# Moving TensorE's operands to one residue of 512 bytes in SBUF

### Which function is being tuned?

```python
# block 1: one of 4 matrices C[e] (512 x 512), chosen by the token's id, used three times
h = layernorm(x)
y = (silu(h @ C[e].T) * (h @ C[e].T)) @ C[e].T
x = x + tanh(g_xattn) * y
# block 2: two of 6 experts by the mean of the sequence; hidden width 352
h = layernorm(x)
p = softmax(h.mean(axis=1) @ gate_W.T); pick the best 2, normalise
x = x + tanh(g_ffn) * sum(p_k * (gelu(h @ W1[k] + b1[k]) @ W2[k] + b2[k]))
```

### Which lines change?

The tensors that TensorE reads (the weights `w_*`, `h`, `hT_*`, `a`, `aT_*`, the identities, `ones`) are allocated first, one behind another, and all have a size that is a multiple of 512 bytes. Then comes the region that holds `ctx_hi`, `ctx_lo` and what is laid over it; in it `x1_even`, whose 8224 bytes are 32 more than a multiple of 512, goes from the first to the last place. Before, the weights lay 32 bytes behind a multiple of 512 as counted from `ctx_hi`, `h`, `hT_*`, `a` and `aT_*` 64 bytes. The rows of the first weights behind the first 128 columns keep their pitch of 224 floats, 896 bytes (`REST`). Some small tables of the routing now lie inside `w_raw[0]`, before the weights arrive there. `part_of` writes the same ranges of the weights in another form. No instruction is added or removed.

```diff
-    W1N = KD * F2
+    REST = F2 - P
+    W1N = KD * P + KD * REST
...
+        w_raw = [sb(f"w_raw{s}", [P, WN]) for s in range(2)]
+        w_hi = [sb(f"w_hi{s}", [P, WN], FP32R) for s in range(2)]
+        w_lo = [sb(f"w_lo{s}", [P, WN], FP32R) for s in range(2)]
+        h = sb("h", [P, D])
+        hT_hi = sb("hT_hi", [P, KD, P], FP32R)
+        hT_lo = sb("hT_lo", [P, KD, P], FP32R)
+        a = sb("a", [P, F1])
+        aT_hi = sb("aT_hi", [P, KF1, P], FP32R)
+        aT_lo = sb("aT_lo", [P, KF1, P], FP32R)
+        ident = sb("ident", [P, P])
+        neg_ident = sb("neg_ident", [P, P], FP32R)
+        ones = sb("ones", [P, P])
+        act_last = sb("act_last", [P, S])
+
         X1B = TT * DS
         CTX = E * KD * F1 * 4
-        FIRST = [X1B * 4, TT * D * 4, 2 * S * 4, KD * S * 4, KD * S * 4]
+        FIRST = [TT * D * 4, 2 * S * 4, KD * S * 4, KD * S * 4, X1B * 4]
         region = (nc.sbuf_base + 31) // 32 * 32
         sb("region", [P, (2 * CTX + sum(FIRST)) // 4])
...
+        def part_of(tensor, piece):
+            if piece == 1:
+                return tensor[:, PARTS[1]].rearrange("p (k f) -> p k f", k=KD)[:, :, 0:F2 - P]
+            if piece == 0:
+                return tensor[:, PARTS[0]].rearrange("p (k f) -> p k f", k=KD)
+            return tensor[:, PARTS[2]]
...
+        used = [IDC * 2 * TILES // 2]
+
+        def table(*shape):
+            start = used[0]
+            used[0] = start + math.prod(shape)
+            assert used[0] <= WN - D
+            flat = w_raw[0][:, start:used[0]]
+            if len(shape) == 1:
+                return flat
+            return flat.rearrange("p (a b) -> p a b", b=shape[1])
+
+        col_i = table(P).bitcast(I32)
...
+        least = table(E + 1, IDC)
+        member = table(E, IDC)
...
             def split_low(b, s, piece):
                 dve.wait_ge(hi_done[s], len(PARTS) * b + piece + 1)
-                place = PARTS[piece]
-                dve.tensor_tensor(w_lo[s][:, place], w_raw[s][:, place], w_hi[s][:, place].bitcast(FP32),
+                dve.tensor_tensor(part_of(w_lo[s], piece), part_of(w_raw[s], piece), part_of(w_hi[s], piece).bitcast(FP32),
                                   ALU.subtract).then_inc(lo_done[s], 1)
...
-                        col0 = k * P if c == 0 else KD * P + k * (F2 - P) + (c - 1) * P
+                        col0 = k * P if c == 0 else KD * P + k * REST + (c - 1) * P
```

More of the change, by code:

```diff
@@ L16 @@
 from contextlib import ExitStack
+import math
 import concourse.bass as bass
@@ L132, in flamingo_kernel @@
         place = [2 * CTX + sum(FIRST[:i]) for i in range(len(FIRST))]
[L133 to L137, removed]
+        h2 = at("h2", [P, TT * D], FP32, place[0])
+        act = at("act", [P, 2, S], FP32, place[1])
+        h2T_hi0 = at("h2T_hi0", [P, KD * S], FP32R, place[2])
+        h2T_lo0 = at("h2T_lo0", [P, KD * S], FP32R, place[3])
+        x1_even = at("x1_even", [P, X1B], FP32, place[4])
         x1_odd = at("x1_odd", [P, X1B], FP32, (2 * KD + FC) * S * 4)
@@ L148, in h2T_of @@
             return ctx_hi[:, place], ctx_lo[:, place]
-        w_raw = [sb(f"w_raw{s}", [P, WN]) for s in range(2)]
-        w_hi = [sb(f"w_hi{s}", [P, WN], FP32R) for s in range(2)]
-        w_lo = [sb(f"w_lo{s}", [P, WN], FP32R) for s in range(2)]
         b1_rows = sb("b1_rows", [NE, F2])
         b1T = sb("b1T", [P, FC, NE])
-        act_last = sb("act_last", [P, S])
         a2_hi = ctx_hi[:, 2 * KD * S:(2 * KD + FC) * S].rearrange("p (c t) -> p c t", t=S)
@@ L171, in flamingo_kernel @@
         part = sb("part", [P, 1])
-        ident = sb("ident", [P, P])
-        neg_ident = sb("neg_ident", [P, P], FP32R)
         below = sb("below", [P, P], BF16)
@@ L176, in flamingo_kernel @@
         ones_h = sb("ones_h", [P, P], BF16)
-        ones = sb("ones", [P, P])
         half = sb("half", [P, 1])
@@ L182, in flamingo_kernel @@
         ids_f = sb("ids_f", [P, IDC])
-        least = sb("least", [P, E + 1, IDC])
-        member = sb("member", [P, E, IDC])
+        least = table(E + 1, IDC)
+        member = table(E, IDC)
         scan0 = sb("scan0", [P, 1 + E * IDC])
@@ L194, in flamingo_kernel @@
         base = sb("base", [P, E])
-        ranks = sb("ranks", [P, E, IDC])
+        ranks = table(E, IDC)
         rank = sb("rank", [P, IDC])
@@ L201, in flamingo_kernel @@
         own_tile = sb("own_tile", [P, IDC])
-        jump = sb("jump", [P, E, IDC])
+        jump = table(E, IDC)
         ahead = sb("ahead", [P, IDC])
@@ L212, in flamingo_kernel @@
         unused = sb("unused", [P, TILES])
-        ended = sb("ended", [P, TILES, 2 * E])
+        ended = table(TILES, 2 * E)
         te = sb("te", [P, TILES])
@@ L326, in load_experts @@
                     raw = w_raw[s]
-                    for place, width in ((PARTS[0], slice(0, P)), (PARTS[1], slice(P, F2))):
-                        sp.dma_start(raw[:, place].rearrange("p (k f) -> p k f", k=KD),
+                    for piece, width in ((0, slice(0, P)), (1, slice(P, F2))):
+                        sp.dma_start(part_of(raw, piece),
                                      w1[bass.ds(e, 1), :, width].rearrange("o (k p) f -> p (o k) f", p=P)
@@ L814, in split_high @@
                     wait_pair(sc, b - 1, s)
-                place = PARTS[piece]
-                sc.activation(w_hi[s][:, place], w_raw[s][:, place], ACT.Copy).then_inc(hi_done[s], 1)
+                sc.activation(part_of(w_hi[s], piece), part_of(w_raw[s], piece), ACT.Copy).then_inc(hi_done[s], 1)
             def gelu_of(b, s, c, e):
```

### What did one profiled run look like?

One profiled execution on the slowest core, in us unless ns is written; L12 is line 12 of the kernel. 1 busy time (PEld: TensorE's weight loads), 2 busy tenths in 40 slices (PEclk: granted clock), 3 DMA queues, 4 the chain that ended last, 5 costly groups with the idle time before them and its releaser, 6 DMA issues.

```text
span 299.0 us, 4422 instructions
## 1 busy us (share of the span) xinstructions
PE 283.6 (95%) x1390; PEld 225.7 (75%) x1390; DVE 206.1 (69%) x457; ACT 108.2 (36%) x187; POOL 65.8 (22%) x93
## 2 busy tenths in 40 slices
PE   0987999999999999999999999999999999999995
PEld 0865888888888888877776877877777787877874
DVE  7797687887788799597769555786465853846133
ACT  1583223222222325354254273435442372442010
POOL 3531144554544455333240000000000000000000
PEclk9999999999999999999999999999999999999999
DMA  6931012223235222129415009740476106630003
GB/s 216 375 118 35 0 49 94 70 72 106 74 90 202 98 70 81 61 72 320 163 46 178 0 1 282 248 141 0 153 236 220 62 2 193 193 142 0 1 0 140
DMA packets 21489, 34.44 MB, mean 115 GB/s; under 512 B 1864, under 2 KB 10062, under 8 KB 21468
## 3 DMA queue, kind: packets, MB, share of 16 engines
q1 hardware_dynamic: 18400, 24.16, 25.2%
q0 software_dynamic: 3040, 9.98, 10.2%
q10 hardware_dynamic: 28, 0.02, 0.0%
HBM read 24.97 MB, written 9.19 MB: 114 GB/s over the span
## 4 chain that ended last, share of the span: by engine, by line
PE 87%; DVE 6%; ACT 3%; DMA 2%; issue 1%; SPq 0%; ACTq 0%; DVEq 0%
PE bank L929 33%; PE bank L905 15%; PE bank L907 14%; PE bank L906 14%; PE bank L920 3%; PE bank L913 2%; DMA raw_ctx<-in_ctx 2%; PE bank L1011 2%; ACT ctx_hi L779 2%; PE bank L968 1%; DVE x_odd L685 1%; DVE w_lo L665 1%; DVE a L592 1%; PE bank L975 1%; PE bank L1020 1%
## 5 line engine op out<-in xcount | busy, mean ns | idle before, releaser
L905 PE MATMUL bank<-w_lo,ctx_hi 128*128 128x512 f32 (+1 forms) x96 | 38.5, 401 | 0.3 <-DVE ctx_lo L678 0.3
L907 PE MATMUL bank<-w_hi,ctx_lo 128*128 128x512 f32 (+1 forms) x96 | 37.9, 395 | 0.0
L906 PE MATMUL bank<-w_hi,ctx_hi 128*128 128x512 f32 (+1 forms) x96 | 37.9, 395 | 0.0
L665 DVE TENSOR_TENSOR w_lo<-w_raw,w_hi 128x512 fp32r<-128x512 f32 (+2 forms) x24 | 27.7, 1175 | 3.5 <-ACT w_hi L816 3.5
L905 PE MATMUL bank<-ctx_lo,w_hi 128*128 128x512 f32 (+1 forms) x72 | 28.8, 401 | 0.0
L906 PE MATMUL bank<-ctx_hi,w_hi 128*128 128x512 f32 (+1 forms) x72 | 28.4, 395 | 0.0
L907 PE MATMUL bank<-ctx_hi,w_lo 128*128 128x512 f32 (+1 forms) x72 | 28.4, 394 | 0.0
L677 DVE TENSOR_SCALAR ctx_hi<-act,mix 128x512 fp32r<-128x512 f32 x16 | 7.8, 487 | 28.6 <-ACT act L824 28.6
L764 ACT ACTIVATE a<-bank 128x512 f32<-128x512 f32 x19 | 11.4, 598 | 43.2 <-PE bank L929 43.2
L824 ACT ACTIVATE act<-bank,b1T 128x512 f32<-128x512 f32 x16 | 10.9, 689 | 44.3 <-PE bank L907 43.0
L759 ACT ACTIVATE aT_hi<-bank 128x512 fp32r<-128x512 f32 x18 | 10.8, 599 | 42.0 <-PE bank L920 42.0
(11 more groups left out here) (167 smaller groups left out, 559.9 us busy)
## 6 DMA issues: line engine op xcount, KB each, us to landing
raw_ctx<-in_ctx SPq DMA_DIRECT2D x4, 1024.0 KB, 9.4
w_raw<-in_L_ffn_W SPq DMA_DIRECT2D x8, 512.0 KB
w_raw<-in_L_ffn_W SPq DMA_DIRECT2D x8, 448.0 KB, 5.1
x_even<-x_scratch SPq DMA_DIRECT2D x8, 257.0 KB, 3.6
x_odd<-x_scratch SPq DMA_DIRECT2D x8, 257.0 KB, 3.3
w_raw<-in_L_ffn_W SPq DMA_DIRECT2D x8, 256.0 KB, 4.3
out<-x_even SPq DMA_DIRECT2D x8, 256.0 KB, 2.3
out<-x_odd SPq DMA_DIRECT2D x8, 256.0 KB, 2.1
```

Of the source, the lines that this page charges most:

```text
L665: dve.tensor_tensor(w_lo[s][:, place], w_raw[s][:, place], w_hi[s][:, place].bitcast(FP32), ALU.subtract).then_inc(lo_done[s], 1)
L905: pe.matmul(dst, s_hi, m_lo, start=first, stop=False)
L906: pe.matmul(dst, s_hi, m_hi, start=False, stop=False)
L907: return pe.matmul(dst, s_lo, m_hi, start=False, stop=last)
```

### What were the times without the change?

| what | value |
|---|---|
| time, median of 3 runs | 406.35 us |
| the three runs | 300.65, 570.64, 406.35 us |
| the profiled execution's own time | 300.6 us |
| its span in the profile | 299.0 us |
| TensorE's mean granted clock in it | 1.000 |
| TensorE busy | 283.6 us (95%) in 1390 matmuls |
| weight loads busy | 225.7 us (75%) |
| VectorE busy | 206.1 us (69%) |
| ScalarE busy | 108.2 us (36%) |
| GpSimd busy | 65.8 us (22%) |

### What happened to the run time?

Run time went down by 1.0%.

The changed kernel takes 297.08 us (median of six runs, 296.55 to 297.71). Against runs of the kernel before on the same chip the ratio is 0.9898, with a 95% interval of 0.9873 to 0.9923: 1.0% faster, some 3.1 us of 300.6. Two of the six runs of the kernel before, 570.64 and 406.35 us, stood far apart from the other four (299.58 to 300.65) and are left out of the ratio; with all six its median is 300.6 us.

What follows compares the result with a forecast made beforehand. The prediction took TensorE to bound the kernel, with 888 of 1032 matmuls each gaining 2.5 ns, 2.2 us in all: 300.6 - 2.2 = 298.4 us. The range was 287 to 406 us.

Steps and rivals of the forecast that it cites:

- That TensorE bounds the kernel and that any shortening counts in full: Whole kernel: TensorE busy 283.6 of 299.0 us at full clock, so only a shorter distance between matmuls moves the end.
- A gain per matmul of 2.5 ns: Large matmuls: stationary and moving operands at the same residue save some 2.5 ns per matmul.
- 888 matmuls gaining alike, 2.2 us: All 1032 matmuls of 512 columns except 144: each gains 2.5 ns, 2.2 us together, all on the path.
- The 144 matmuls that keep the pitch of 896 bytes: Matmuls whose stationary rows keep that pitch and share no common residue, so they were left out of the gain.
- a true multiple of 512 might give up to 20 ns: Per matmul, if distance to a true multiple of 512 counts: 17.8 us over 888, or 283 us; no row shows it.
- the 213 ns that the prediction took as the floor: Each large matmul: streaming 512 columns at 2.4 GHz takes 213 ns, so 20 ns at most could go.
- weight load and stream would collide at one residue and make it 318 us: Strongest way to be slower: meeting in memory costs the next matmul another 20 ns; slower in all had chance 0.08.
- The range, 287 to 406 us: Kernel time around the forecast 298.4 us; reaches up to slow runs, as the change does nothing against them.
- the prediction's own larger gain: Whole kernel: 20 ns off each of 888 matmuls, 17.8 us, giving 283 us; faster by over 2% had chance 0.26.

### Why was the prediction right, and which term was too small?

The main cause is the distance in memory between the stationary operand that TensorE loads and the moving one that it streams; what counts is the difference of their residues (addresses modulo 512 bytes; 256 bytes apart proved as good as 0). Before the change the stationary operand lay 32 bytes below the moving one in the output layer, and a step there (from one matmul's start to the next) took 234 ns; with one residue it took 227 ns. In block 1 it lay 64 bytes above. TensorE, which sets the end, got through the two blocks in 3.06 us less. With block 1's stationary operands alone moved away again by 64 bytes, block 1 gave back 1.45 us (127.70 to 129.15 us), the kernel took 298.13 us, and the output layer stayed at 227 ns.

- **That TensorE bounds the kernel and that any shortening counts in full: right.** It was busy for 95% before and after, at a mean granted clock of 1.000 and 0.998. The two blocks shrank by 1.34 and 1.72 us, in sum 3.06 us, and the time by 1.0% of 300.6 us, 3.1 us. No wait took the place of the time saved: the span less TensorE's busy time is 15.4 us before and 15.7 after.
- **A gain per matmul of 2.5 ns: the term that was too small.** Spread over the 888 matmuls that were to gain, 3.06 us is 3.4 ns each. The 2.5 ns came from the first group of 12 matmuls of the hidden layer, 2.77 us against 2.80 elsewhere, as both operands shared a residue there already. That mean held a passage: the group follows block 1, whose operands were 64 bytes apart, and only its last three steps (154.65 to 155.33 us) had settled, at 0.68 / 3 = 227 ns. In the changed kernel, where block 1 shares the residue as well, the same group takes 153.00 - 150.28 = 2.72 us, 227 ns from its first step on. With block 1's operands alone moved away again, its first six steps are back at 232 ns. The settled step says 6 ns, which is right for the output layer, whose steps of 128 rows fell by 6.5 ns on the mean (233.4 to 226.9). But for all 888 it gives 5.3 us, more than came. That the mixed 2.5 ns lay so near the 3.4 is in part luck.
- **888 matmuls gaining alike, 2.2 us: right in kind, uneven in fact.** Block 1 gained 1.34 us over 456 matmuls, 2.9 ns each, and most of it in the second half of each product of 12: the mean of steps 2 to 6 went from 232.7 to 231.3 ns, that of steps 7 to 11 from 233.0 to 228.5. Each product stands behind four transposes, so a passage like the one in the first hidden group would explain it; no run tests that.
- **The 144 matmuls that keep the pitch of 896 bytes: rightly left out of the sum.** The second hidden group took 2.79 us after 2.80. With a pitch of 1024 bytes it took 2.72. But the reason given, no common residue of 512, is only half right: 256 bytes between the operands costs next to nothing in the output layer (226.8 ns).
- **That a true multiple of 512 might give up to 20 ns: did not come, and was not run.** The common residue of the changed kernel is 128, not 0. With all operands 32 bytes further on, at 160, no multiple of 64 any more, it took 297.3 us, as good, so nothing points to the single address. The steps stop at 227 ns, 14 above the 213 ns that the prediction took as the floor.
- **That weight load and stream would collide at one residue and make it 318 us: did not come.** One residue, or 256 bytes between the two, is the best position that was measured.
- **The range, 287 to 406 us: wider than was needed.** The six runs lie between 296.55 and 297.71 us. Its lower end lay above the 283 us of the prediction's own larger gain, and no reason was given for that.

### What carries over to other kernels?

Where TensorE runs back to back with a new stationary operand for each matmul (here float32r, 128x128 on 512 columns), measure the distance from one start to the next, and not the recorded duration. If it differs between stages of like shape, compare the addresses of the two operands modulo 256 bytes: here 0 and 256 bytes apart cost 227 ns a step, and 32 bytes below or 64 above 233 to 234, so the order of the allocation was worth 1% of the kernel. Read such a distance from steps that have settled: a mean over the first dozen after another stage showed 2.5 ns where the settled steps showed 6. And do not give the settled gain to every matmul: block 1's steps, in dozens between transposes, gained 2.9 ns.

### What did the runs show that was not expected?

The sign of the distance counts. With the region of the context matrices and the activations 64 bytes further on, block 1's stationary operand lies 64 below its moving one and the output layer's 64 above: block 1 kept its gain (127.90 us) and the output layer lost it. With the region 448 bytes further on, which mirrors the two signs, block 1 lost it (129.02 us). The table holds mean distances between starts, in ns, worked out from the starts in the traces (those under 300 ns): of block 1's products with the low part as the stationary operand, and of the output layer's with 128 rows. The first column is the residue of the stationary operand minus that of the moving one.

| bytes | block 1, low part | output layer |
|---|---|---|
| 0 (changed kernel) | 228.1 | 226.9 |
| 0 (all operands 32 bytes further on) | 228.4 | 227.1 |
| 256 (region of context and activations moved) | 228.3 | 226.8 |
| 64 below | 229.0 | 230.5 |
| 32 below | not run | 233.4 |
| 64 above | 232.7 to 232.9 | 233.4 |

The weight load itself does not change. The timeline of the changed kernel with both queues of TensorE (PE the matmuls, PEld the loads) shows that the load of the next operand starts with the stream of the current one:

```profile
194.99 0.39 PE L925 MATMUL bank<-w_lo,ctx_hi 128*128 128x512 f32 x1
194.99 0.19 PEld L926 LDWEIGHTS bank<-w_hi,ctx_hi 128*128 128x128 f32 x1
195.22 0.39 PE L926 MATMUL bank<-w_hi,ctx_hi 128*128 128x512 f32 x1
195.23 0.19 PEld L927 LDWEIGHTS bank<-w_hi,ctx_lo 128*128 128x128 f32 x1
```

The page's mean for a load in the output layer is 188 ns before and after, and yet the next matmul starts 6.5 ns earlier. That the two reads get in each other's way in memory fits this, and the dependence on their distance; that is argued and not shown, since no view tells what a matmul waits for inside the array. The Trainium skill, page "TensorE: Matmul & The Clock Gate", section "Step-by-step: what each phase is for", says that weight loads and the moving operand have read ports of their own, so that a load takes no read bandwidth from the running matmul. By that alone the step would not depend on the two addresses; in the output layer, moving the region of the stationary operand by 64 bytes, with the work unchanged, raised it from 227 to 233 ns.

What is left open: why 64 bytes below costs less than 64 above, and 32 below as much as that; why the 96-column group of the hidden layer does not answer; and whether the passage behind the transposes is why the first steps of block 1's products gain so little.
